# Products of the identity in TensorE's waits between attention and the first expert

## The edit

A helper `keep_clock` puts matmuls of the identity with itself (128 x 128, fp32) into TensorE's queue. They write the first 128 columns of bank 1, and nothing reads the result. There are 34 ahead of the mask matmul (behind a new wait for seven chunks of `z_done`), 22 behind the matmul of the running counts, 24 ahead of the first expert's transposes, 4 between its first and second transposed tile and 7 between its second and third. 91 in all. No other engine's program changes.

```diff
+def keep_clock(pe, t, products):
+
+    for _ in range(products):
+        pe.matmul(t["ps"][:, 1, 0:P], t["ident"][:, :], t["ident"][:, :], start=True, stop=True)
...
+    t["ps"] = ps
...
+        pe.wait_ge(z_done, NCH - 1)
+        keep_clock(pe, t, 34)
         before = ps[:, 0, 0:E * NT]
         pe.wait_ge(const, 3)
         pe.wait_ge(mask_done, 1)
...
         pe.matmul(before, ones[:, :], so_far[:, :, :].rearrange("p e t -> p (e t)"), start=False, stop=True)\
           .then_inc(before_mm, 1)
+        keep_clock(pe, t, 22)
...
                 for s in range(ST):
+                    if e == 0 and k == 0 and s > 0:
+                        keep_clock(pe, t, (4, 7, 0)[s - 1])
                     if k == 0:
                         pe.wait_ge(xe_done, e * ST + s + 1)
...
+        keep_clock(pe, t, 24)
         transposes(0)
```

## The program it belongs to

```python
x = _layernorm(x + attention(x))
logits = jnp.einsum('bsh,eh->bse', x, router_w) + router_b
weights_flat = jax.nn.softmax(logits, axis=-1).reshape(n_tok, n_exp)
topk_vals, topk_idx = jax.lax.top_k(weights_flat, TOP_K)
...
sorted_indices = jnp.argsort(-expert_mask, axis=0)[:cap]
inputs = x_flat[used_idx] * sorted_mask...
h = jax.nn.relu(jnp.einsum('ceh,ehi->cei', inputs, experts_inter))
out = jnp.einsum('cei,eih->ceh', h, experts_out) * in_w[..., None]
combined = jnp.zeros_like(x_flat).at[used_idx].add(out.reshape(-1, hidden))
combined = combined + x_flat * (noop_w * noop_mask)[:, None]
x = _layernorm(x + combined)
```

## Where the time went without the edit

| what | us |
|---|---|
| median of 3 runs | 1088.57 |
| the runs | 1086.23, 1088.57, 1089.16 |
| the profiled execution | 1090.49 |
| its span, first to last instruction | 1088.8 |
| TensorE busy in the span | 1032.1 (95%) |
| ScalarE busy | 822.2 (76%) |
| VectorE busy | 434.4 (40%) |
| GpSimd busy | 304.7 (28%) |
| mean granted clock of TensorE | 0.976 |

### One profiled run, no edit

One profiled execution on the slowest core, in us unless ns is written; L12 is line 12 of the kernel. 1 busy time (PEld: TensorE's weight loads), 2 busy tenths in 40 slices (PEclk: granted clock), 3 DMA queues, 4 the chain that ended last, 5 costly groups with the idle time before them and its releaser, 6 DMA issues.

```text
span 1088.8 us, 38328 instructions
## 1 busy us (share of the span) xinstructions
PE 1032.1 (95%) x16912; PEld 674.9 (62%) x16912; DVE 434.4 (40%) x1016; ACT 822.2 (76%) x832; POOL 304.7 (28%) x454
## 2 busy tenths in 40 slices
PE   7999899999999999999999999999997389999996
PEld 4555565566576675875655756757586246666665
DVE  4778333452342332225334624323257611111163
ACT  3564799999999999999999999999976154111154
POOL 2333122122121121112221521211340244654433
PEclk9999899999999999999999999999999579999999
DMA  5765312222222111112342121120209236544473
GB/s 160 226 204 166 112 56 74 61 58 71 56 63 58 50 47 44 49 43 72 92 116 59 48 79 50 50 62 23 84 12 302 46 106 179 127 112 113 115 278 128
DMA packets 76521, 104.73 MB, mean 96 GB/s; under 512 B 13742, under 2 KB 62524, under 8 KB 76348
## 3 DMA queue, kind: packets, MB, share of 16 engines
q1 hardware_dynamic: 65708, 87.94, 26.4%
q0 software_dynamic: 6080, 9.06, 4.0%
q10 hardware_dynamic: 4560, 5.19, 1.5%
HBM read 66.49 MB, written 31.48 MB: 90 GB/s over the span
## 4 chain that ended last, share of the span: by engine, by line
PE 48%; ACT 30%; issue 8%; DVE 2%; DMA 0%; another core or an unknown queue 0%; POOL 0%; ACTq 0%; POOLq 0%; DVEq 0%
ACT prob L976 29%; PE ps L932 15%; PE ps L956 13%; PE ps L1691 9%; PE ps L1677 8%; PE ps L1356 2%; PE ps L1665 1%; PE ps L1375 1%; DMA xe<-z_rows,slot_token 0%; ACT acc L1745 0%; POOL out_dram L1977 0%; DVE o_rec L1005 0%; ACT heads L1718 0%; ACT unused L1389 0%
## 5 line engine op out<-in xcount | busy, mean ns | idle before, releaser
L976 ACT ACTIVATE prob<-ps 128x1536 f32<-128x1536 f32 (+4 forms) x504 | 664.7, 1465 | 22.1 <-PE ps L932 20.7
L932 PE MATMUL ps<-q_stack,k_stack 99*32 99x128 bf16 (+19 forms) x8390 | 450.0, 304 | 10.8 <-ACT prob L976 7.3
L956 PE MATMUL ps<-prob,v_head 128*32 128x128 f32 (+7 forms) x7228 | 445.3, 339 | 0.7 <-DVE prob L987 0.7
L932 PEld LDWEIGHTS ps<-q_stack,k_stack 123*32 123x32 bf16 (+3 forms) x8390 | 238.7, 96 | 179.4 <-ACT prob L976 107.0
L956 PEld LDWEIGHTS ps<-prob,v_head 128*32 128x32 f32 x7228 | 251.4, 109 | 66.6 <-issue 4.6
L987 POOL TENSOR_TENSOR prob<-prob,near_bias 128x128 f32<-128x128 f32 x256 | 125.7, 495 | 530.5 <-ACT prob L976 530.2
L987 DVE TENSOR_TENSOR prob<-prob,near_bias 128x128 f32<-128x128 f32 x256 | 83.6, 334 | 430.8 <-ACT prob L976 430.5
L1005 DVE RECIPROCAL o_rec<-o_den 128x128 f32<-128x128 f32 x128 | 113.0, 922 | 0.6
L1677 PE MATMUL ps<-xeT,w 128*128 128x512 f32 x224 | 101.5, 611 | 3.9 <-DVE hT L1899 3.2
L1754 ACT ACTIVATE hT<-ps 128x512 f32<-128x512 f32 x28 | 16.7, 596 | 113.7 <-PE ps L1677 96.3
L1691 PE MATMUL ps<-w,hT 128*128 128x256 f32 x448 | 98.8, 382 | 0.0
(11 more groups left out here) (166 smaller groups left out, 604.1 us busy)
## 6 DMA issues: line engine op xcount, KB each, us to landing
qk_parts<-split SPq DMA_DIRECT2D x32, 384.0 KB, 3.2
w<-L_ffn_experts_inter_dram SPq DMA_DIRECT2D x7, 1024.0 KB
w<-n_L_ffn_experts_out_dram SPq DMA_DIRECT2D x7, 1024.0 KB
q_stack<-qk_parts SPq DMA_DIRECT2D x31, 192.0 KB
k_stack<-qk_parts SPq DMA_DIRECT2D x31, 192.0 KB
z_rows<-v SPq DMA_DIRECT2D x8, 516.0 KB, 9.2
xin<-in_L_attn_x_dram ACTq DMA_DIRECT2D x8, 512.0 KB, 5.1
heads<-o_out SPq DMA_DIRECT2D x128, 32.0 KB, 2.4
```

The lines of the kernel that those rows point to most:

```text
L932: mm = pe.matmul(ps[k:k + keys, SLOT_BANKS * (c % 2) + bank, col:col + z - a], k_st[n % STACKS][0:rows, kb * P + k:kb * P + k + keys], q_s ...
L956: mm = pe.matmul(ps[32 * g:32 * g + 32, 6 + n % 2, column:column + width * times], vh[n % 2][:, kb, :], moving, start=g not in begun, stop ...
L976: act.activation(prob[:, c % RING, 0:at + z - a], ps[:, bank:bank + SLOT_BANKS, :].rearrange("p c n -> p (c n)")[:, 0:at + z - a], ACT.Exp ...
```

## Measured

New time over old: 0.9982, so close to no change.

| | us |
|---|---|
| before, median of 20 runs | 1088.3 (1085.84 to 1091.6) |
| changed, median of 20 runs | 1086.41 (1084.97 to 1088.65) |
| ratio, 95% interval | 0.9982 (0.9975 to 0.9989) |
| profiled execution of the changed kernel | 1085.39, span 1083.6 |

The change is 0.18% faster, 1.9 us, in place of the 3.4 us that were forecast: inside the range, within 0.3%.

What follows compares the result with a forecast made beforehand. TensorE was taken as the bound, busy nearly throughout except around the routing, whose waits leave a slow clock behind them. Start 0.8 us sooner plus up product 2.6 us made 3.4 us, giving 1085.2 us from the median; range 1081.0 to 1088.3.

Steps and rivals of the forecast that it cites:

- The clock is held to the small matmuls, falls there, and is back before the up product: TensorE's clock in the routing: full until the small matmuls, falling there, back some 4 us after the later products start.
- rival 4: Clock rises in the products but falls before the up product, or rises only within it; 0.6 us left, 1088.0; chance 0.08.
- Small matmuls, 0.3 us: Routing's 56-column matmuls (L1375): a faster clock gains 0.3 us, between nothing and 1.2 us.
- rival 1: Clock held through the routing's small matmuls too: gain 4.5 us, 1084.1 us; chance 0.17.
- 0.053 us at 2.4 GHz: Time of one small routing matmul at full clock, taken from 0.107 us at 1.2 GHz; used for the 1.2 us bound.
- The products are hidden but for 0.2 us: Added identity matmuls fit TensorE's waits; those around the first expert's transposes cost all but about 0.2 us hidden.
- Transposes and copies, 0.6 us; start of the up product 0.8 us sooner: Before the first expert: full clock saves 0.6 us on transposes and copies; up product starts 0.8 us sooner, at 870.8.
- The up product, 2.6 us: First expert's up product: 5.2 us at half clock become 2.6 us at full clock, gaining 2.6 us on the path.
- the second fall of the clock I leave as they are: 0: Clock drop at about 890 us, after 3.1 us of idling, lasting until 897.2; assumed unchanged, gain 0.
- the unexplained wait: First expert's up product: 3.18 us TensorE wait before 889.65 for a ScalarE result whose matmuls were done; assumed unchanged.
- Rival 2: The unexplained wait goes, and the second clock fall with it: gain 8.0 us, 1080.6 us; chance 0.13.
- Rival 3: Added products neither hold nor lift the clock and lie on the path: transposes 6.5 us late, 1095.1 us; chance 0.10.

## Review

### Why the prediction was right, and where its sum was not

- *The clock is held to the small matmuls, falls there, and is back before the up product:* right, and shown by the windows in all three profiles, so rival 4 did not come true. L1366's kind took 0.28 us, as forecast.
- *Small matmuls, 0.3 us (rival 1: 1.2 us):* wrong. The step was "0.053 us at 2.4 GHz", half of the row at 1.2 GHz. They start 0.100 us apart at both levels and the stage took 6.87 us in both kernels; the prediction's 0.107 us is a little over the pace, as 6.87 us for 64 also holds a pause between the two picks (0.36 us from one start to the next). Rival 1 had no gain to offer, whatever the clock did. The Trainium skill has a rule that I passed over: the page "TensorE: Matmul & The Clock Gate", section "LDWEIGHTS (loading the stationary operand)", gives a load's time as its columns over 1.2 GHz. By that, 128 columns are an estimated 107 ns. The two paces measured, 0.100 us and 0.096 us, are a little under it. That a load paces them would fit the page; the runs show only that neither the clock nor, for the most part, the stride does.
- *The products are hidden but for 0.2 us:* right in size. 24 took 6.8, 6.6 and 7.7 us in the three profiles (7.2 forecast). In two profiles the third or the fourth transpose still waits for ScalarE; in the third profile both stand right behind products, and the up product starts 33.6 instead of 33.5 us behind the projection.
- *Transposes and copies, 0.6 us; start of the up product 0.8 us sooner:* 34.1 to 34.4 us became 33.5 to 33.6, some 0.7 us, about what this term and the matmul of the counts make. The products around the transposes alone bring it (33.6 us), those of the routing alone do not (34.2 us).
- *The up product, 2.6 us:* too large. 5.2 us at half clock was one execution. The second profile of the kernel before has about 4 us, and its product took 16.0 us against 14.0: 2.0 us.
- *"the second fall of the clock I leave as they are: 0":* this is the step that failed most in its mechanism. The fall of the first profile of the kernel before stood behind the unexplained wait and is not the rule there; two of three profiles of the changed kernel have a fall of their own, 1.7 us each. At two in three this takes back 1.1 us, an estimate from three profiles.
- The terms as measured: 0.7 + 2.0 - 1.1 = 1.6 us, to which the unexplained wait adds where the kernel before has it (5 us at the third mark, one profile of four). The median moved by 1.9 us. How much of it the wait makes is not settled: four profiles are too few, and its cause was not found. The same holds for the pause at the end and for the 1.3 us of the routing's products alone. Rival 2 was near what the first pair of profiles shows (7.9 us at the third mark) but not what the median shows.
- Rival 3 did not come true: the products hold and lift the clock, and so do transposes. Its price was right: 0.22 us for each product on the path.
- The three terms that were off (small matmuls, up product, second fall) all made the gain too large. That 1086.41 us lies in the range is owed to its width, 1081.0 to 1088.3: a gain over 0.3% had been given 0.57, one within it 0.33.

### What to carry to other kernels

Before crediting a faster clock to a stage, look for rows of the same instruction at both levels: the matmuls of 56 columns, each with weights of its own, gained nothing here. Fill only the wait ahead of the first dense stage (35 products did here what 91 did), keep them inside the wait, since each one beyond it costs its full length, and then look for the next short wait behind it, where a gain in clock can be lost again (1.7 us here). A cost read from a clock's fall or rise differs from one execution to the next by more than a microsecond: profile the kernel before more than once, and split each profile by marks, so that differences ahead of the change and behind it are not put down to it.

### What the runs showed of the hardware that was not expected

The small matmuls keep a pace of 0.100 us at 1.2 and at 2.4 GHz, and 0.096 us with weights side by side. Transposes of the identity lifted the clock after 2.8 us, as products did. The clock can fall behind a stretch without any long wait: 1.51 us of idling and four spaced transposes, in three of seven profiles. In one of four executions of the kernel before, VectorE's and ScalarE's next relus began 4.1 and 3.2 us after the records of TensorE that they wait for had ended (the 3.83 us in the earlier trace rows); no row names a cause, and it was not reproduced.
